# A fused attention and FFN kernel: weight slices asked for by another engine, and sums in another order

### Which function is being tuned?

```python
def layer(x):                                  # x: (4, 2048, 2048)
    xn = layernorm(x)
    # attention without softmax, 16 heads of 128
    Q, K = relu(xn @ Wq.T + bq) * decay, relu(xn @ Wk.T + bk) * decay
    V = xn @ Wv.T + bv
    Z = 1.0 / (Q @ K.sum(tokens) + 1e-6)
    s = ((Q @ (K.T @ V)) * Z) @ Wo.T + bo
    # FFN of one layer, with a layer norm of its own and weights by sign
    xn2 = layernorm(xn) * ln_weight + ln_bias
    g = silu((xn2 @ sign(Ws).T) * max(abs(Ws)) * gamma + beta)
    return x + s * g
```

### What was edited?

The FFN slices of all blocks but the extra first one (WSX) are issued by GpSimd, between its other loads, instead of SyncE. In the FFN blocks sign2 of the next block stands after the copy of the fifth product instead of before it. The sixteen chunks of the second norm are split 2, 4, 4, 4, 2 over five steps instead of 3, 3, 3, 3, 4; its operand sums (t_sum) and the first max0 stand at other steps. In the output stage os_first, os_rest and ot_sum change places, and the small matmul that spreads the maximum comes after the first two products of the output stage.

```diff
 def x2_chunks(g, b):
-    return range(3 * b, KC if b == 4 else 3 * b + 3) if g == 3 and b < 5 else ()
+    if g < 3 or b > 4:
+        return None, None, ()
+    if b in (0, 4):
+        return None, (0, 14)[b // 4], ((1, 15)[b // 4],)
+    return 4 * b - 2, 4 * b - 1, (4 * b, 4 * b + 1)
+
+def t_sums(g, b):
+    return {(3, 4): (None, 1), (3, 5): (2, 3), (3, 6): (4, None)}.get((g, b), (None, None))
...
 # sync_prog
     if g == 3 and b == 5:
         E.wait_ge(sem["p4"], NPB * (NG - 1) + 4)
-        E.wait_ge(sem["x2"], KC)
-        load_ws(0, 0)
...
 after_pairs(NG - 1, 7)
-E.wait_ge(sem["p7"], NKV)
 E.wait_ge(sem["od_out"], 16 * 12)
-load_ws(1, 1)
-E.wait_ge(sem["sg1"], 1)
-E.wait_ge(sem["mx"], 2)
-load_ws(0, 1)
 for b in range(1, NB):
-    if b + 1 < NB:
-        E.wait_ge(sem["sg2"], b + 1)
-        E.wait_ge(sem["mx"], 2 * b + 1)
-        load_ws(1, b + 1)
-        E.wait_ge(sem["sg1"], b + 1)
-        E.wait_ge(sem["mx"], 2 * b + 2)
-        load_ws(0, b + 1)
     if b == 1:
         den_out(NG - 1)
     if b == 2:
         den_back(NG - 1)
...
 # pool_prog, behind the loads of the last K/V group
+E.wait_ge(sem["p4"], NPB * (NG - 1) + 4)
+E.wait_ge(sem["x2"], KC)
+load_ws(0, 0)
+E.wait_ge(sem["p7"], NKV)
+load_ws(1, 1)
+E.wait_ge(sem["sg1"], 1)
+E.wait_ge(sem["mx"], 2)
+load_ws(0, 1)
 for do in range(KC):                     # output weights
     if do == 0:
+        E.wait_ge(sem["sg2"], 2)
+        E.wait_ge(sem["mx"], 3)
+        load_ws(1, 2)
+        E.wait_ge(sem["sg1"], 2)
+        E.wait_ge(sem["mx"], 4)
+        load_ws(0, 2)
         E.wait_ge(sem["p4"], NKV)
         E.wait_ge(sem["f1"], 2)
     if do == 2:
+        for b in range(2, NB - 1):
+            E.wait_ge(sem["sg2"], b + 1)
+            E.wait_ge(sem["mx"], 2 * b + 1)
+            load_ws(1, b + 1)
+            E.wait_ge(sem["sg1"], b + 1)
+            E.wait_ge(sem["mx"], 2 * b + 2)
+            load_ws(0, b + 1)
         E.wait_ge(sem["sg1"], NB)
...
 # act_prog, FFN block b
     if b == 0:
         relu_j(NKV - 1)
-        sign2(1)
     else:
         y21_out(b - 1)
-        if b + 1 < NB:
-            sign2(b + 1)
...
     E.copy(out=E5[:, :], in_=BZ).then_inc(sem["e5"], 1)
+    if b + 1 < NB:
+        sign2(b + 1)
...
 # vec_prog: K/V steps
-    if n == NKV - 1:
-        max0(0)                          # before c11
...
-    if g == 3 and b in (5, 6):
-        t_sum(2 * b - 9)                 # and t_sum(2 * b - 8) later in the step
...
+    if t_second is not None:
+        t_sum(t_second)
+    if n == NKV - 2:
+        max0(0)
...
 # vec_prog: last FFN block and output blocks
     if b == NB - 1:
...
+        os_first(0)
         ot_sum(1)
...
     else:
-        os_first(0)
         ot_sum(2)
...
+os_rest(0)
 E.wait_ge(sem["mc_mm"], 2)
...
-os_rest(0)
 ot_sum(3)
 for n in range(NB):
     if n:
         od22(n - 1)
+        if n == 1:
+            os_first(1)
         os_rest(n)
         y_row2(n - 1)
-    if n + 1 < NB:
+    if 0 < n < NB - 1:
         os_first(n + 1)
...
 # pe_prog: the matmul of the maximum
-E.wait_ge(sem["mc"], 3)
-E.matmul(out=pt[0][:, 128:129], lhsT=ones[:, :], rhs=s11r[0:1, 128:129], start=True,
-         stop=True).then_inc(sem["mc_mm"], 1)
...
     if n == 0:
         f_p4(NB - 1)
+        E.wait_ge(sem["mc"], 3)
+        E.matmul(out=pt[0][:, 128:129], lhsT=ones[:, :], rhs=s11r[0:1, 128:129], start=True,
+                 stop=True).then_inc(sem["mc_mm"], 1)
```

More of the change, by code:

```diff
@@ L357, in after_pairs @@
                         swap_head(a // 2)
-            def load_ws(w, b):
-                E.dma_start(out=WS[w][:, :], in_=ap["ws"][(2 * b + w) * 128:(2 * b + w + 1) * 128, :]
-                            ).then_inc(sem[f"ws{w}_in"], 16)
             load_x(0)
@@ L453, in load_w, with load_ws @@
                                 ).then_inc(sem[f"wr{g % 2}{j}_in"], 16)
+            def load_ws(w, b):
+                E.dma_start(out=WS[w][:, :], in_=ap["ws"][(2 * b + w) * 128:(2 * b + w + 1) * 128, :]
+                            ).then_inc(sem[f"ws{w}_in"], 16)
             E.memset(epsc[:, :], EPS_LN).then_inc(sem["cst"], 1)
@@ L658, in act_prog @@
                     sign2(0)
-                kcs = x2_chunks(g, b)
-                if kcs:
-                    x2_out(kcs[0])
+                x2_first, x2_second, x2_rest = x2_chunks(g, b)
+                if x2_first is not None:
+                    x2_out(x2_first)
                 E.wait_ge(sem["p5"], n + 1)
@@ L669, in act_prog @@
                     normalise(9 + 2 * n)
-                if kcs:
-                    x2_out(kcs[1])
+                if x2_second is not None:
+                    x2_out(x2_second)
                 E.wait_ge(sem["p6"], n + 1)
@@ L679, in act_prog @@
                 k_relu(KSi, E1, 2 * b, "kri")
-                for kc in kcs[2:]:
+                for kc in x2_rest:
                     x2_out(kc)
@@ L1069, in vec_prog @@
                 early_pair, late_pair = pairs_in(g, b)
-                kcs = x2_chunks(g, b)
+                x2_first, x2_second, x2_rest = x2_chunks(g, b)
+                t_first, t_second = t_sums(g, b)
                 if n:
@@ L1109, in vec_prog @@
                     pair(early_pair)
-                if kcs:
-                    x2_mul(kcs[0])
-                if g == 3 and b in (5, 6):
-                    t_sum(2 * b - 9)
+                if x2_first is not None:
+                    x2_mul(x2_first)
+                if t_first is not None:
+                    t_sum(t_first)
                 if late and n < 3:
@@ L1117, in vec_prog @@
                     s_one(n + 1)
-                if kcs:
-                    x2_mul(kcs[1])
+                if x2_second is not None:
+                    x2_mul(x2_second)
                 E.wait_ge(sem["p2"], n + 1)
@@ L1135, in vec_prog @@
                     t_four(g)
-                for kc in kcs[2:]:
+                for kc in x2_rest:
                     x2_mul(kc)
-                if g == 3 and b in (5, 6):
-                    t_sum(2 * b - 8)
+                if t_second is not None:
+                    t_sum(t_second)
+                if n == NKV - 2:
+                    max0(0)
                 if n == NKV - 1:
```

### What does the profiler show before the change?

How to read it: one execution, slowest core, us unless ns; L and a number is a source line. 1 busy time by engine, 2 the same in 40 slices (tenths; PEclk the granted TensorE clock), 3 DMA queues, 4 the chain that set the end, 5 groups by cost and what they waited for, 6 DMA issues and landing times.

```text
span 790.3 us, 12202 instructions; the slowest of 8 cores (781.7 to 790.3 us)
## 1 busy us (share of the span) xinstructions
PE 744.8 (94%) x3795; PEld 350.6 (44%) x3795; DVE 499.1 (63%) x729; ACT 266.5 (34%) x344; POOL 43.4 (5%) x89
## 2 busy tenths in 40 slices
PE   1699999999999999999999999999998899999997
PEld 1354444455544444444444454444443344444443
DVE  4540002898456745468454778879875577788877
ACT  3562211454511211112212125451354344334342
POOL 0021100000200000000000000000010001212100
PEclk9999999999999999999999999999999899999999
DMA  8999994651490377711785200316186975989962
GB/s 244 251 170 169 188 196 135 153 162 34 63 151 1 54 124 111 115 50 34 115 126 91 71 28 17 64 45 177 54 222 170 266 228 168 216 178 241 254 230 107
DMA packets 36061, 108.08 MB, mean 137 GB/s; under 512 B 5120, under 2 KB 6272, under 8 KB 32032
## 3 DMA queue, kind: packets, MB, share of 16 engines
q1 hardware_dynamic: 24480, 73.75, 32.8%
q0 software_dynamic: 11520, 33.56, 27.6%
HBM read 126.03 MB, written 14.81 MB: 178 GB/s over the span
## 4 chain that ended last, share of the span: by engine, by line
PE 80%; DMA 9%; DVE 4%; issue 3%; ACT 2%; SPq 1%; DVEq 0%; ACTq 0%; POOLq 0%
PE pm L1305 64%; PE pm L1254 12%; DMA xf<-x 3%; DMA WS<-ws 2%; PE kvp L1284 2%; DMA WQ<-wq 2%; PE pt L1241 1%; DMA dn<-m_RB 1%; PE pt L1266 1%; DVE x2tmp L894 1%; DVE m_bst L755 1%; ACT x2T L553 1%; ACT xn L525 1%; DVE XT L823 1%; DVE m_E L820 1%
## 5 line engine op out<-in xcount | busy, mean ns | idle before, releaser
L1305 PE MATMUL pm<-WT,SX 128*128 128x512 bf16 x512 | 120.9, 379 | 1.5 <-ACT m_E L675 0.7
L1305 PE MATMUL pm<-WR,SX 128*128 128x512 bf16 x512 | 120.9, 379 | 0.7 <-ACT m_E L665 0.7
L1305 PE MATMUL pm<-WR,XT 128*128 128x512 bf16 x512 | 121.0, 379 | 0.0
L1254 PE MATMUL pm<-XT,WQ 128*128 128x512 bf16 x512 | 112.7, 382 | 2.5 <-DVE XT L769 2.3
L542 ACT ACTIVATE m_KSj<-m_Kt,m_decf 128x512 bf16<-128x512 f32 x32 | 23.2, 724 | 189.8 <-DVE m_Kt L820 189.8
L1254 PEld LDWEIGHTS pm<-XT,WQ 128*128 128x128 bf16 x512 | 50.1, 98 | 63.3 <-issue 4.9
L1305 PEld LDWEIGHTS pm<-WR,SX 128*128 128x128 bf16 x512 | 49.9, 98 | 60.4 <-issue 1.2
L1305 PEld LDWEIGHTS pm<-WR,XT 128*128 128x128 bf16 x512 | 49.7, 98 | 59.8 <-issue 1.3
L1305 PEld LDWEIGHTS pm<-WT,SX 128*128 128x128 bf16 x512 | 48.5, 98 | 55.6 <-issue 3.8
L755 DVE BATCH_NORM_STATS2 m_bst<-xf 128x6 f32<-128x512 f32 x64 | 39.5, 679 | 47.4 <-DMA xf<-x 47.2
L1305 PE MATMUL pm<-WT,XT 128*128 128x512 bf16 x256 | 60.4, 379 | 0.9 <-DVE m_Vxj L820 0.8
(11 more groups left out here) (142 smaller groups left out, 886.1 us busy)
## 6 DMA issues: line engine op xcount, KB each, us to landing
xf<-x SPq DMA_DIRECT2D x16, 1024.0 KB, 9.1
WS<-ws SPq DMA_DIRECT2D x15, 1024.0 KB, 7.0
WQ<-wq POOLq DMA_DIRECT2D x16, 512.0 KB, 18.9
WR<-wk POOLq DMA_DIRECT2D x16, 512.0 KB, 11.2
WR<-wv POOLq DMA_DIRECT2D x16, 512.0 KB, 13.5
m_RB<-rc SPq DMA_DIRECT2D x32, 256.0 KB, 6.3
xres<-xT SPq DMA_DIRECT2D x16, 512.0 KB, 8.8
yT<-outF SPq DMA_DIRECT2D x15, 512.0 KB, 7.2
```

What stands on the lines that cost most here:

```text
L1254: m = E.matmul(out=pm[u % 4][:, :], lhsT=WQ[dq][:, kc * 128:(kc + 1) * 128], rhs=XT[:, kc * SEQ + tt * 512:kc * SEQ + (tt + 1) * 512], sta ...
L1305: m = E.matmul(out=bank, lhsT=lhs(k), rhs=rhs(k), start=(first and k == 0), stop=(last and k == 7), skip_group_check=True)
```

### What were the times without the change?

| | before |
|---|---|
| median of 3 runs | 793.3 us (791.66 to 893.77) |
| the profiled execution's own time | 791.9 us |
| its span on the slowest core (7) | 790.3 us |
| spans of the eight cores | 789.0, 786.3, 783.2, 790.1, 789.2, 781.7, 783.0, 790.3 us |
| TensorE busy (core 7) | 744.8 us, 94% |
| VectorE, ScalarE, GpSimd busy | 499.1, 266.5, 43.4 us |
| TensorE busy, 460 to 490 us and 520 to 536 us | 28.28 of 30, 14.92 of 16 us |
| TensorE busy, 600 to 613 us and 613 to 627 us | 9.48 of 13, 10.19 of 14 us |
| TensorE busy, 670 to 700 us | 27.73 of 30 us |

### What was predicted before the run?

TensorE, busy 94% of the span, was taken as the bound, its idle time and lost clock as winnable. 6.6 + 2.5 + 1 + 0.5 = about 10.6 us off 793.3 gave 782 us, range 775 to 790.

### Faster or slower?

Faster: a run takes 0.5% less time than it did.

The changed kernel takes 788.1 us (median of 20 runs, 785.4 to 792.7) against 792.1 us (median) for the kernel before: a ratio of 0.995, 95% interval 0.9938 to 0.9963. That is 4 us where about 10.6 were forecast; the measured time lies 6 us above the 782 us of the forecast.

The account below looks back on a forecast made before the run.

Parts of the forecast that it names:

- the size of the FFN gain: FFN stage: the second wait should vanish (6.6 us), and half of the first wait's 5.1 us is counted, 2.5 us.
- What bounds the FFN stage: FFN stage: TensorE waits for ScalarE's copy of the fifth product, behind a sign awaiting its late slice; 11.7 us lost.
- the second wait: FFN stage, TensorE's later wait for the fifth product's copy, behind the sign beginning at 626.29 us; should vanish, 6.6 us.
- half of the first: FFN stage, wait behind the sign at 605.67 us: 5.1 us, half counted because slices queue behind 2 MB of output weights.
- The copy ahead of the sign: FFN blocks, ScalarE's queue: the fifth product's copy no longer stands behind the sign; counted within the two waits' gain.
- The second norm's spreading: Second norm's chunks spread differently over the steps: put at 0.5 us won.
- The reordered output sums: Output stage: reordering takes perhaps 1 us off the 1.7 us of waits for VectorE.
- The strongest way to the other side: FFN slices from GpSimd take 5 us longer, five or six blocks stall, about 805 us; chance of slower 0.05.
- The start: Time of the kernel before, from which the forecast subtracts its gain: 793.3 us.

### Why was the prediction wrong?

The change was forecast to take 10.6 us off, to 782 us, and took 4 us off, to 788.1 (0.995, interval 0.9938 to 0.9963). The main cause of the outcome is that two of its parts work against each other. GpSimd's early requests for the FFN weight slices shorten the FFN stage by 3.5 us as a mean of the cores, and the new spread of the second norm over the K/V steps lengthens the K/V stage by 2.5 us on every core (418.7 to 421.2). With the slices back on SyncE and all else changed the kernel took 791.2 us, all but the time of before, and its FFN stage 108.0 us instead of 104.5. With the norm alone put back it took 785.5 us, and the mean of its cores fell by 2.4 us. As means of the cores' stages, slices and signs won 4.3 us, the new place of the small matmul that spreads the maximum 1.3 and the output stage 1.1, and the K/V stage lost 2.5: 4.2 us. Two steps of the forecast failed: the size of the FFN gain, and the sign of the second norm's term.

- *What bounds the FFN stage* was right: TensorE waited for a copy held up by a sign, and the sign for a slice asked for behind the denominators' round trip. On core 7 of the kernel before, 11.7 us were read as lost there; on that core the stage fell from 113.6 to 102.2 us, by 11.4, of which 1.3 belong to that matmul.
- *The size of the FFN gain*, 6.6 us for the second wait and 2.5 for half of the first, 9.1 together, was too large: it measured 4.3 us as a mean of the cores (5.6 with the small matmul, 110.1 to 104.5). The forecast took the waits of one core for what the time can lose. On core 7 TensorE waited 7.3 us for the copy; on the eight cores it was 3.3 to 8.4, 6.0 as a mean. Those waits are gone, but the forecast gave the second back whole, and put nothing for waits of other kinds that take their place: 3.4 us of TensorE's waits in the stage as a mean, up to 6.6 on core 0, where it now stands 4.7 us behind VectorE's wait of 9.0 us for the reciprocals' broadcast. When the attention products were put one block later, the wait for reciprocals went and one for a slice's sign took its place (up to 3.49 us; stage 103.9 us). When 2 MB of output weights were asked for later, a slice behind them came late (9.11 us of waiting on VectorE; stage 106.9 us, time 789.5).
- *The copy ahead of the sign* was counted with the early request. With the sign put back ahead of the copy, the kernel took 788.8 us, its FFN stage 105.1 us instead of 104.5, and the mean of its cores was the same within 0.2 us. As long as the slices are early, this part is worth next to nothing.
- *The second norm's spreading*, put at 0.5 us won without a reason, had the wrong sign: the K/V stage lost 2.5 us. A chunk costs more than its 1.28 us on VectorE: the next one must wait until ScalarE has read the temporary tile (1.15 us and the handing over). One pair of chunks back to back costs 1.35 us of idleness ahead of a sum that TensorE needs. The kernel before had one such step, its last; the change has three. The operand sums and the first maximum, which moved too, were put back in the same run, and one of the four waits stands behind such a sum, so their share is not shown.
- *The reordered output sums*, put at 1 us, came out near it: TensorE's waits for VectorE's sums there went from 1.7 to 0.2 us, and the output stage, which now holds the small matmul, fell from 106.7 to 105.6 us on every core. What the forecast put at nothing is the small matmul's old place between the two stages: 1.3 us on every core. Neither was run alone; in the experiments, all of which kept both, the output stage was 105.6 to 106.0 us as a mean.
- *The strongest way to the other side*, slices landing 5 us later from GpSimd, came in part: the median went from 7.0 to 9.3 us on the slowest core and from 6.5 to 8.2 as a mean of the cores, and VectorE waits for slices in more places. The stage still got shorter. The comparison with loads of 512 KB at 11.2 to 18.9 us was a poor one: those are asked for several at once, and 512 KB is what they write in bf16; they read 1 MB of f32, as much as a slice.
- *The start* was 793.3 us, the median of three runs; over 20 runs it is 792.1. That is 1.2 us of the 6 us between 782 and 788.1.

The mean of the cores fell by more than the time, from 787.5 us over 13 timed runs to 782.5 over 20. In the kernel before, the slowest core stood 3.3 us above that mean, and in the changed kernel 4.0, with six different cores being the slowest in 20 runs. So the slowest of eight took back 0.7 us.

The Trainium skill, "DMA: Bandwidth & Descriptors", section "Issuing engines are not separate DMA queues", says that requests from different engines interleave on the same 16 DMA engines. By that rule, freeing the slices from SyncE's order can't free them from its traffic; the trace agrees: the DMA share of the slowest core is 1.04 from 590 to 600 us, and SyncE's 256 KB broadcasts, asked for at 611.27, 0.2 us behind a slice of GpSimd, were waited for until 620.70.

### What carries over to other kernels?

Moving a load to an idle engine's queue can win what the load lost by standing behind an unrelated wait (here 3.5 us): read the DMA share of the stretch first, and ask which transfer is the next to be late. When a stage is measured between two matmuls, look at what else stands between them: here 1.3 us of a gain of 5.6 belonged to another part of the change. Where two engines hand chunks to each other through one buffer, count the round trip of a chunk and not its busy time, and keep other work between two chunks. With a metric of the slowest of eight cores, take the waits of all cores and forecast from their mean and their largest stage, not from one core's waits alone.

### What did the runs show of the hardware that was not expected?

The time from request to landing was not a matter of the issuing engine alone. As a mean of the eight cores' medians, the same slices from GpSimd landed after 8.2 us with the whole change, 8.3 with the output weights moved, and 7.0 with the attention products one block later; from SyncE they landed after 6.5 us in the kernel before and 6.4 with the slices put back.

A wait of TensorE can cost more than itself, but did not always. Behind 4.70 us of idleness on core 0 eight matmuls took 3.56 us instead of 1.89, near half the rate, as at the lower of TensorE's two levels (1.2 against 2.4 GHz); the granted clock of the stretch from 620 to 630 us, most of it after the wait, was 0.83. The length of the wait alone does not tell: with the sign ahead of the copy, eight matmuls behind 3.12 us took 3.56 us on one core, and with the slices on SyncE, eight behind 3.60 us took 1.89, at a granted clock of 1.00 from 612 to 618 us.
